# Column tiles for the product of probabilities with values and ones, in an adaLN transformer layer on eight cores

## The chip, the cores and the metric

The kernel runs on one Trainium2 chip, the same program on its 8 cores. Each core computes one of the 8 batch elements; the cores exchange nothing. The metric is device time in microseconds (us) of the slowest core. Most executions of a kernel agree within 0.3%.

## The reference, cut to what matters

One layer on `x` of shape (8, 2048, 1024): an attention half and a feed-forward half, each with a layer norm whose scale, shift and gate come from a small vector `c`.

```python
h = _layernorm(x) * (1 + ca) + sa
# attention: 16 heads of 64, 2048 tokens, after another layer norm with ln_gamma, ln_beta
q, k, v = (x @ Wq, x @ Wk, x @ Wv)            # each split into 16 heads of 64
scores  = einsum('bhqd,bhkd->bhqk', q * scale, k * scale)     # scale**2 = 1/8
weights = softmax(scores, axis=-1)
out     = einsum('bhqk,bhkd->bhqd', weights, v)
x = x + ga * (out.reshape(b, s, 1024) @ Wo)
h = _layernorm(x) * (1 + cb) + sb
x = x + gb * ternary_linear(quantised(h))
```

The softmax is `exp(s - bound)` divided by its sum over the keys. The change is in the product of the exponentials with `v`, and in the sum that they are divided by.

## The kernel before, in words

There is no scheduler. Each engine has its own instruction list, written by hand; semaphores (`s_qk`, `s_exp`, `s_pv`, `s_o`, ...) connect them, and SBUF and PSUM addresses are fixed. There are three stages: the layer norm with the first projections (to about 152 us of the profiled span), the attention (152 to 709 us), and the output projection with the feed-forward half (to the end). The change touches the attention alone.

**The attention in steps.** Work goes in 512 steps `s`. A step covers one head of a pair of heads, a block of 512 queries and two tiles of 128 keys (`j` and `j + 8`). Eight steps are one *block* `h` (64 in all): one head with one query block.

- TensorE `qk(s)` makes two scores tiles, 128 keys x 512 queries each (L832, L833). The contraction is over 64 rows, so the two products sit in the upper and lower half of the array's rows (*row tiles*) and run together.
- ScalarE applies `Exp` to both, 128 x 1024 elements in one instruction (L447), and writes bf16 probabilities into `pr`, a ring of 7.
- TensorE `pv(s)` multiplies both halves of `pr` with the values (L842). The stationary tile is 128 keys x 128 columns of `vt`: per pair of heads `vt` holds 64 value columns of one head, 64 columns of ones, 64 value columns of the other. A slice of 128 columns thus yields 64 rows of weighted values and 64 rows that all hold the sum of the probabilities. All 16 products of a block add up in PSUM bank 6.
- VectorE `head_out` copies the 64 value rows out (L585) and transposes the 64 rows of sums (L586), then takes reciprocals and multiplies (L591 to L601).

**TensorE's order.** It is the loop over `m` (L916), two steps each; four `m` make a block, `b = m % 4`. Each begins with a wait for ScalarE (`s_exp`) and two `qk`. Then come:

- `b = 0`: the last two `pv` of the block before (4 matmuls), and `fill` 0 to 2, three of the eight matmuls of a projection for the next pair of heads (L862);
- `b = 1`: `fill` 3 and 4, then `norm` (L872), which waits for `head_out` of the block before (`s_o`) since it writes the same PSUM bank 6, then `fill` 5 to 7;
- `b = 2`: three `pv` (6 matmuls); in blocks 0 to 15 also half of `values` (L883, four matmuls of 256 columns);
- `b = 3`: in blocks 0 to 15 the other half of `values`; in nine later blocks a `spread` (L897, L901: small f32 products); then three `pv`.

`fill` and `norm` stop after block 57 and 58. `fill`, `norm`, `values` and `pv` use the whole array. VectorE has further work in blocks 18 to 62 (sums of modulation weights, gates, unpacking of ternary weights).

Of the kernel before, what the change touches and what calls it, by code (L numbers as in the profile page):

```python
# [24 lines left out]
def build_nc():  # L25
# [16 lines left out]
    def sb(name, shape, dt, kb):  # L42
        return nc.alloc_sbuf_tensor_at(name, shape, dt, offset=BASE + int(kb * KB)).ap()
# [26 lines left out]
    pr = sb("pr", [128, 7, 1024], BF16, 160)  # L70
# [24 lines left out]
    def small(name, shape, dt):  # L95
        n = int(np.prod(shape[1:])) * (2 if dt == BF16 else 4)
        t = sb(name, shape, dt, cur[0] / KB)
        cur[0] += -(-n // 32) * 32
        return t

    onesf = small("onesf", [128, 128], F32)
    onesb = small("onesb", [128, 128], BF16)
# [40 lines left out]
    PS = nc.psum_tensor("PS", [128, 8, 512], F32).__enter__()  # L143
# [66 lines left out]
    with nc.Block() as blk:  # L210
# [551 lines left out]
        def _(t):  # L762

            t.wait_ge(s_scb, 1)
            for n in range(16):
                t.wait_ge(d_w[n % 12], 16 * (n // 12 + 1))
                for c in range(2):
                    ins = t.matmul(PS[:, 2 * (n // 8) + c, :], scb[:, n % 8, :],  # L768
                                   wst[n % 12][:, c * 512:(c + 1) * 512],
                                   start=(n % 8 == 0), stop=(n % 8 == 7))  # L770
# [13 lines left out]
            for b in range(4):  # L784
                t.wait_ge(s_x2, b + 1)
                c = slice(b * 512, (b + 1) * 512)
                if b > 0:
                    t.wait_ge(s_sqr, (0, 2, 4, 5)[b])
                for j in range(2 if b < 2 else 1):
                    for k in range(FC):  # L790
                        ins = t.matmul(PS[:, j, :], wqk[:, 0, 1 - j, k, :], x2T[:, k, c],  # L791
                                       start=(k == 0), stop=(k == FC - 1))
# [43 lines left out]
            def pv(s):  # L836
                p, hd, j = s // 64, (s // 8) % 2, s % 8
                vt = vt0 if p < 4 else vt1
                m = slice(64 * hd, 64 * hd + 128)
                for h in range(2):  # L840
                    c = slice(512 * h, 512 * h + 512)
                    ins = t.matmul(PS[:, 6, :], vt[:, j + 8 * h, p % 4, m],  # L842
                                   pr[:, s % 7, c], start=(j == 0 and h == 0),
                                   stop=(j == 7 and h == 1))
                ins.then_inc(s_pv, 1)

            def fill(u, ks):
# [68 lines left out]
            for m in range(NS // 2):  # L916
                h, b = m // 4, m % 4
                t.wait_ge(s_exp, 2 * m + 1)
                for s in (2 * m + 2, 2 * m + 3):
                    if 2 < s < NS:  # L920
                        qk(s)
                if b == 0:
                    if h == 0:
                        t.wait_ge(s_vl, 4)
                    else:
                        pv(8 * h - 2)
                        pv(8 * h - 1)
                    fill(h, range(0, 3))
                elif b == 1:
                    fill(h, range(3, 5))  # L930
                    norm(h - 1)
                    fill(h, range(5, 8))
                elif b == 2:
                    if h >= 1:
                        t.wait_ge(s_o, h)
                        if unit(h - 1) is not None:
                            t.wait_ge(s_nm, norms_before(h - 1) + 1)
                    for s in range(8 * h, 8 * h + 3):
                        pv(s)
                    values(h, range(0, 4))  # L940
                else:
                    values(h, range(4, 8))
                    spread(h)
                    for s in range(8 * h + 3, 8 * h + 6):
                        pv(s)
# [4 lines left out]
            for k in range(NT + 4):  # L950
                if k < NT:
# [6 lines left out]
                    for c in range(2):  # L958
                        for d in range(NP):
                            ins = t.matmul(PS[:, 2 * (k % 2) + c, :],  # L960
                                           attn[:, d, k * 128:(k + 1) * 128],
                                           wop[:, d, c * 512:(c + 1) * 512],
                                           start=(d == 0), stop=(d == NP - 1))
                    ins.then_inc(s_wop, 1)
                if k >= 4:
# [8 lines left out]
                    for c in range(2):  # L974
                        for f in range(FC):
                            ins = t.matmul(PS[:, 4 + 2 * (i % 2) + c, :], qT[:, i % 4, f, :],  # L976
                                           wtf[:, f, c * 512:(c + 1) * 512],
                                           start=(f == 0), stop=(f == FC - 1))
# [35 lines left out]
```

## Time and profile before

| | us |
|---|---|
| median of 3 runs | 860.47 (859.38 to 867.7) |
| profiled execution | 857.77 |
| its span on the slowest core (core 5) | 856.0 |
| other cores | 851.3 to 854.3 |

The profile is of one execution on the slowest core. Busy times of TensorE are of modelled ends: a matmul of 512 columns is shown as 0.38 us long, though the next one starts 0.22 us after it. So the start times are read here. PEld is the load of a matmul's stationary tile. Where several instructions of one kind follow each other, a timeline row merges them, with their count; the start of the next row then tells how long they took.

### The profile page before, as it was taken

The numbers are of one execution on the slowest core, as the hardware profiler recorded it, in microseconds if no ns is written. First come the engines' busy times: TensorE is split into PE (matmuls) and PEld (weight loads), VectorE is DVE, ScalarE is ACT, GpSimd is POOL, SyncE is SP. The second block draws the span as 40 slices with busy tenths as digits, with TensorE's granted clock in tenths as the row PEclk, the third lists the DMA queues.
The fourth block names the chain that finished last, engine by engine and source line by source line (L and its number), as shares of the span: only waits on it lengthen the run. The fifth ranks groups of instructions, "written<-read, shape, count | busy, mean of one in ns | idle before, by whom it ended". The sixth has DMA issues, their size and how long they took to land.

```text
span 856.0 us, 12486 instructions; the slowest of 8 cores (851.3 to 856.0 us)
## 1 busy us (share of the span) xinstructions
PE 740.1 (86%) x3552; PEld 261.9 (31%) x3552; DVE 537.5 (63%) x947; ACT 656.7 (77%) x724; POOL 121.2 (14%) x158
## 2 busy tenths in 40 slices
PE   0850797999999999999999999999999878879877
PEld 0320343333333323333223232323232223334322
DVE  6176843445555446666676767667665546688885
ACT  1015783799999999999988899999999993545542
POOL 2030100110010011111012012002000201332231
PEclk9985898999999999999999999999999999989998
DMA  7999343030020024234226224344210441445644
GB/s 219 304 279 154 50 69 77 12 36 7 17 32 13 16 62 84 84 93 84 78 71 129 60 69 83 69 78 90 80 42 13 168 127 50 111 137 175 157 87 172
DMA packets 85251, 79.99 MB, mean 93 GB/s; under 512 B 63296, under 2 KB 71488, under 8 KB 85184
## 3 DMA queue, kind: packets, MB, share of 16 engines
q1 hardware_dynamic: 59024, 46.16, 21.5%
q0 software_dynamic: 26160, 33.04, 17.2%
q8 instruction: 30, 0.49, 0.2%
q14 instruction: 37, 0.30, 0.1%
HBM read 60.31 MB, written 8.39 MB: 80 GB/s over the span
## 4 chain that ended last, share of the span: by engine, by line
PE 64%; DVE 13%; DMA 7%; ACT 6%; issue 6%; DVEq 1%; SPq 1%; ACTq 0%; POOL 0%; POOLq 0%
PE PS L842 26%; PE PS L832 15%; PE PS L862 11%; DMA x2T<-yr 3%; PE PS L872 3%; DVE hr L752 2%; DVE hr L755 2%; DVE x L722 2%; PE PS L768 2%; ACT jkb L455 2%; DMA wst<-wmod 2%; PE PS L883 2%; DMA xt<-x 2%; PE PS L791 1%; ACT pr L447 1%
## 5 line engine op out<-in xcount | busy, mean ns | idle before, releaser
L447 ACT ACTIVATE pr<-PS,negB 128x1024 bf16<-128x1024 f32 x512 | 529.2, 1120 | 28.9 <-PE PS L833 22.6
L842 PE MATMUL PS<-pr,vt 128*128 128x512 bf16 x1024 | 255.1, 382 | 0.2 <-DVE nq L644 0.2
L842 PEld LDWEIGHTS PS<-pr,vt 128*128 128x128 bf16 x1024 | 86.8, 98 | 152.4 <-issue 76.7
L862 PE MATMUL PS<-x2T,wqk 128*128 128x512 bf16 x464 | 128.8, 380 | 0.6 <-DVE vt L632 0.6
L585 DVE COPY ot<-PS 64x512 f32<-64x512 f32 x64 | 44.1, 688 | 119.5 <-PE PS L842 119.1
L832 PE MATMUL PS<-q_sw,k_sw 64*128 64x512 bf16 x256 | 77.2, 382 | 5.4 <-ACT pr L447 5.4
L832 PE MATMUL PS<-q_st,k_st 64*128 64x512 bf16 x256 | 77.1, 380 | 4.6 <-ACT pr L447 3.7
L833 PE MATMUL PS<-q_st,k_st 64*128 64x512 bf16 x256 | 77.4, 383 | 0.0
L833 PE MATMUL PS<-q_sw,k_sw 64*128 64x512 bf16 x256 | 77.3, 381 | 0.0
L976 PE MATMUL PS<-wtf,qT 128*128 128x512 bf16 x256 | 61.0, 395 | 17.9 <-DVE x L729 17.9
L960 PE MATMUL PS<-wop,attn 128*128 128x512 bf16 x256 | 59.0, 386 | 7.0 <-DVE x L722 7.0
L328 POOL TENSOR_TENSOR gsq<-gpr,halfc 128x1 f32<-128x1 f32 x32 | 18.2, 569 | 327.0 <-DVE gpr L574 326.9
L862 PEld LDWEIGHTS PS<-x2T,wqk 128*128 128x128 bf16 x464 | 40.2, 97 | 59.7 <-issue 25.5
L455 ACT ACTIVATE jkb<-x 128x1024 bf16<-128x1024 f32 x16 | 16.9, 1057 | 54.2 <-DVE x L722 54.2
L366 POOL TENSOR_TENSOR x<-x,gbias 128x1024 f32<-128x1024 f32 x16 | 37.7, 2354 | 119.1 <-DVE hr L755 119.1
L791 PE MATMUL PS<-x2T,wqk 128*128 128x512 bf16 x48 | 15.8, 498 | 42.4 <-DVE x2T L514 42.4
L768 PE MATMUL PS<-wst,scb 128*128 128x512 f32 x64 | 29.6, 625 | 24.5 <-DMA wst<-wmod 24.5
L586 DVE STREAM_TRANSPOSE rt<-PS 64x512 f32<-64x512 f32 x64 | 45.7, 714 | 0.9
L780 PE MATMUL PS<-wv,x2T 128*128 128x512 bf16 x192 | 43.0, 379 | 0.0
L976 PEld LDWEIGHTS PS<-wtf,qT 128*128 128x128 bf16 x256 | 25.1, 101 | 53.2 <-issue 27.6
L318 POOL DMA_DIRECT2D wst<-wmod x32 | 19.5, 610 | 147.9 <-DVE macc L612 119.3
L960 PEld LDWEIGHTS PS<-wop,attn 128*128 128x128 bf16 x256 | 25.1, 99 | 39.3 <-issue 10.8
(120 smaller groups left out, 802.5 us busy)
## 6 DMA issues: line engine op xcount, KB each, us to landing
wst<-wmod POOLq DMA_DIRECT2D x32, 512.0 KB, 3.9
wst<-wmod SPq DMA_DIRECT2D x16, 512.0 KB, 19.5
xr<-x SPq DMA_DIRECT2D x16, 512.0 KB, 3.5
out<-x SPq DMA_DIRECT2D x16, 512.0 KB, 3.4
xt<-x SPq DMA_DIRECT2D x8, 512.0 KB, 12.8
xt<-x POOLq DMA_DIRECT2D x8, 512.0 KB, 12.8
q_sw<-q_st SPq DMA_DIRECT2D x64, 64.0 KB, 2.0
wos<-wo POOLq DMA_DIRECT2D x8, 512.0 KB, 5.0
```

The lines of the kernel that those rows point to most:

```text
L366: g.tensor_tensor(x1[:, k % 7, :], x1[:, k % 7, :], gbias[:, :], ALU.add).then_inc(s_xg, 1)
L447: a.activation(pr[:, s % 7, :], bank2(2 * (s % 3)), AF.Exp, bias=negB[:, 4 * (p % 2) + qb:4 * (p % 2) + qb + 1], scale=0.125).then_inc(s_e ...
L585: v.tensor_copy(ot[val, o, :], PS[val, 6, :])
L586: v.transpose(rt[val, o, :], PS[den, 6, :]).then_inc(s_o, 1)
L768: ins = t.matmul(PS[:, 2 * (n // 8) + c, :], scb[:, n % 8, :], wst[n % 12][:, c * 512:(c + 1) * 512], start=(n % 8 == 0), stop=(n % 8 == 7))
L780: ins = t.matmul(PS[:, bank, :], x2T[:, k, i * 128:(i + 1) * 128], wvh[:, k, :], start=(k == 0), stop=(k == FC - 1))
L832: t.matmul(PS[:, b, :], ke, qe, start=True, stop=True)
L833: t.matmul(PS[:, b + 1, :], ko, qo, start=True, stop=True, tile_position=(64, 0)).then_inc(s_qk, 1)
L842: ins = t.matmul(PS[:, 6, :], vt[:, j + 8 * h, p % 4, m], pr[:, s % 7, c], start=(j == 0 and h == 0), stop=(j == 7 and h == 1))
L862: ins = t.matmul(PS[:, 7, :], wqk[:, up % 2, w, k, :], x2T[:, k, ub * 512:(ub + 1) * 512], start=(k == 0), stop=(k == 7))
L960: ins = t.matmul(PS[:, 2 * (k % 2) + c, :], attn[:, d, k * 128:(k + 1) * 128], wop[:, d, c * 512:(c + 1) * 512], start=(d == 0), stop=(d = ...
L976: ins = t.matmul(PS[:, 4 + 2 * (i % 2) + c, :], qT[:, i % 4, f, :], wtf[:, f, c * 512:(c + 1) * 512], start=(f == 0), stop=(f == FC - 1))
```

## The change

Each full-array matmul of `pv` becomes two matmuls of 64 stationary columns each, on the same moving data. The first has 64 value columns and writes the 64 PSUM rows of the values; the second has 64 columns of `onesb`, a 128 x 128 tile of ones that is there already for `norm`, and writes the 64 rows of the sums. The two lie in different halves of the array's columns (*column tiles*): each has tile size 128 x 64, one at column 0, the other at column 64. Which half is which swaps with the head, as before. PSUM bank 6 gets the same content. The semaphore increment moves to the second one of the last pair. All else stays: `vt` still holds its ones, and the lists of the other engines are the same, row for row.

```diff
             def pv(s):
                 p, hd, j = s // 64, (s // 8) % 2, s % 8
                 vt = vt0 if p < 4 else vt1
-                m = slice(64 * hd, 64 * hd + 128)
+                val, den = ((slice(0, 64), slice(64, 128)), (slice(64, 128), slice(0, 64)))[hd]
                 for h in range(2):
                     c = slice(512 * h, 512 * h + 512)
-                    ins = t.matmul(PS[:, 6, :], vt[:, j + 8 * h, p % 4, m],
-                                   pr[:, s % 7, c], start=(j == 0 and h == 0),
-                                   stop=(j == 7 and h == 1))
+                    a, z = (j == 0 and h == 0), (j == 7 and h == 1)
+                    t.matmul(PS[val, 6, :], vt[:, j + 8 * h, p % 4, 128 * hd:128 * hd + 64],
+                             pr[:, s % 7, c], start=a, stop=z)
+                    ins = t.matmul(PS[den, 6, :], onesb[:, 0:64], pr[:, s % 7, c],
+                                   start=a, stop=z)
                 ins.then_inc(s_pv, 1)
```

TensorE's list before, from `pv` at `b = 2` of block 1 to `pv` at `b = 3` (L842 is `pv`, L883 `values`, L832 and L833 `qk`):

```order
L842 MATMUL PS<-pr,vt_48 128x512 [waits s_o,s_nm]
L842 MATMUL PS<-pr,vt_48 128x512 x5
L883 MATMUL PS<-wv_105,x2T 128x256 [waits s_fe]
L883 MATMUL PS<-wv_105,x2T 128x256 x3
L832 MATMUL PS<-q_st,k_st 128x512 [waits s_exp,s_d_swq1]
L833 MATMUL PS<-q_sw,k_sw 128x512
L832 MATMUL PS<-q_st,k_st 128x512
L833 MATMUL PS<-q_sw,k_sw 128x512
L883 MATMUL PS<-wv_105,x2T 128x256 x4
L842 MATMUL PS<-pr,vt_48 128x512 x6
```

The same place with the change, from the last pair at `b = 2` to the first at `b = 3` (L843 is the product with the values, L845 with the ones, L885 `values`):

```order
L843 MATMUL PS<-pr,vt_48 64x512
L845 MATMUL PS<-pr,onesb 64x512
L885 MATMUL PS<-wv_105,x2T 128x256 [waits s_fe]
L885 MATMUL PS<-wv_105,x2T 128x256 x3
L832 MATMUL PS<-q_st,k_st 128x512 [waits s_exp,s_d_swq1]
L833 MATMUL PS<-q_sw,k_sw 128x512
L832 MATMUL PS<-q_st,k_st 128x512
L833 MATMUL PS<-q_sw,k_sw 128x512
L885 MATMUL PS<-wv_105,x2T 128x256 x4
L843 MATMUL PS<-pr,vt_48 64x512
L845 MATMUL PS<-pr,onesb 64x512
```

Where `pv` stood beside `values` with the array in one mode, the array now goes from column tiles to the whole array behind `b = 2`, and from the whole array to column tiles inside `b = 3`.

At `b = 0`, with the change, `pv` ends and `fill` begins (L864 is `fill`, L874 `norm`):

```order
L843 MATMUL PS<-pr,vt_48 64x512
L845 MATMUL PS<-pr,onesb 64x512
L864 MATMUL PS<-x2T,wqk 128x512 [waits s_d_qk1,s_fe,s_vl]
L864 MATMUL PS<-x2T,wqk 128x512 x2
L832 MATMUL PS<-q_st,k_st 128x512 [waits s_exp]
L833 MATMUL PS<-q_sw,k_sw 128x512
L832 MATMUL PS<-q_st,k_st 128x512
L833 MATMUL PS<-q_sw,k_sw 128x512
L864 MATMUL PS<-x2T,wqk 128x512 x2
L874 MATMUL PS<-sq,onesb 128x512 [waits s_o,s_sqr]
```

Here too the mode now changes between `pv` and `fill`, where it did not; `norm` with its wait for `head_out` stands behind that place.

## Rows read from the trace of the kernel before

**Rows 1.** The page, part 1: span; busy us, share of span, instructions.

```profile
span 856.0 us, 12486 instructions; the slowest of 8 cores (851.3 to 856.0 us)
...
PE 740.1 (86%) x3552; PEld 261.9 (31%) x3552; DVE 537.5 (63%) x947; ACT 656.7 (77%) x724; POOL 121.2 (14%) x158
```

**Rows 2.** Chain that ended last, within 298.4 to 438.6, then 656 to 707.

```profile
by line: PE PS L842 45.6%; PE PS L832 26.0%; PE PS L862 22.2%; PE PS L872 4.6%; issue 1.0%; PE PS L883 0.4%; PE PS L833 0.4%
...
by line: PE PS L842 39.3%; PE PS L832 24.6%; ACT pr L447 23.1%; issue 4.5%; PE PS L897 2.1%; PE PS L833 1.6%; DVE rt L586 1.4%; DVE nq L644 1.4%; DVE ot L585 1.4%; PE PS L872 0.8%; ACTq L444 0.2%; ACTq L446 0.1%; DVEq L582 0.0%; DVEq L643 0
```

**Rows 3.** Windows of single blocks: busy us (instructions), granted clock, DMA share, GB/s.

```profile
225.94:235.00 9.06, 9.01 (x52) 3.28 (x50) 4.46 (x10) 8.48 (x8) 0.79 (x2) 1.00 0.06 15
405.70:413.90 8.20, 8.15 (x43) 2.51 (x43) 6.17 (x9) 8.17 (x9) 0.56 (x1) 1.00 0.27 74
438.60:449.30 10.70, 9.15 (x46) 2.95 (x45) 9.13 (x14) 8.44 (x10) 0.93 (x3) 1.00 0.21 64
665.60:673.60 8.00, 6.15 (x35) 1.88 (x34) 4.32 (x5) 8.00 (x10) 2.56 (x6) 1.00 0.78 265
```

**Rows 4.** Timeline of block 29, 407.0 to 411.4: start, us, engine, line, operation.

```profile
407.04 0.39 PE L832 MATMUL PS<-q_sw,k_sw 64*128 64x512 bf16 x1
407.04 0.39 PE L833 MATMUL PS<-q_st,k_st 64*128 64x512 bf16 x1
...
407.26 0.38 PE L832 MATMUL PS<-q_sw,k_sw 64*128 64x512 bf16 x1
407.27 0.38 PE L833 MATMUL PS<-q_st,k_st 64*128 64x512 bf16 x1
...
407.57 1.04 PE L842 MATMUL PS<-pr,vt 128*128 128x512 bf16 x4
...
408.45 0.81 PE L862 MATMUL PS<-x2T,wqk 128*128 128x512 bf16 x3
408.72 0.68 DVE L585 COPY ot<-PS 64x512 f32<-64x512 f32 x1 [0.75 <-PE PS L842]
...
409.19 0.39 PE L832 MATMUL PS<-q_sw,k_sw 64*128 64x512 bf16 x1
...
409.42 0.72 DVE L586 STREAM_TRANSPOSE rt<-PS 64x512 f32<-64x512 f32 x1
...
409.73 0.60 PE L862 MATMUL PS<-x2T,wqk 128*128 128x512 bf16 x2
410.36 0.10 PEld L872 LDWEIGHTS PS<-sq,onesb 128*128 128x128 bf16 x1 [0.52 <-issue]
410.39 0.38 PE L872 MATMUL PS<-sq,onesb 128*128 128x512 bf16 x1
```

**Rows 5.** Timeline of block 8 around `values`: 225.9 to 227.8, then 232.6 to 234.5.

```profile
225.94 0.61 PE L883 MATMUL PS<-wv,x2T 128*128 128x256 bf16 x4
226.38 1.46 PE L842 MATMUL PS<-pr,vt 128*128 128x512 bf16 x6
...
232.62 1.47 PE L842 MATMUL PS<-pr,vt 128*128 128x512 bf16 x6
233.93 0.60 PE L883 MATMUL PS<-wv,x2T 128*128 128x256 bf16 x4
```

**Rows 6.** Timeline of the f32 `spread` of 1 column each, and what follows it.

```profile
458.84 1.59 PE L901 MATMUL PS<-onesf,macc 128*128 128x1 f32 x13
460.29 1.02 PE L842 MATMUL PS<-pr,vt 128*128 128x512 bf16 x4
```

**Rows 7.** Waits in 656 to 707: who for whom, us, times, longest.

```profile
PE PS L832 <- ACT pr L447: 9.1, 11, 1.4
```

## The prediction

> **What bounds the kernel now.** I read the page's totals first [rows 1]: TensorE is busy for 86% of the span, ScalarE for 77%. An average over unlike stages says little, so the chain of waits of the attention comes next. In 298.4 to 438.6 us it runs over TensorE alone: `pv`, `qk`, `fill`, `norm` and 1% issue time [rows 2]. Not a step of `Exp` is on it, although ScalarE is almost as full: a block takes 8.20 us with ScalarE busy for 8.17 of them, while blocks of the same 8 exponentials that do not wait for TensorE take 8.00 [rows 3]. So what TensorE does in a row is the time there, with 0.2 us of ScalarE's slack per block below it. In blocks 0 to 15 TensorE has `values` besides and a block takes 9.06 us, with ScalarE busy for 8.48 [rows 3]: TensorE's time again. Around blocks 33 to 37, 43 to 47, 57 and 58 blocks are longer; the one at 438.6 takes 10.70 us with VectorE busy for 9.13 [rows 3]: VectorE sets the end there. From block 59 on `fill` and `norm` are gone, TensorE is busy for 6.15 of 8.00 us [rows 3], ScalarE is on the chain with 23% [rows 2] and TensorE waits for it [rows 7]: some 1.85 us of slack in each of the last blocks.
>
> So TensorE's cost in about 58 of 64 blocks counts, except where another wait hides it. Each matmul's price is its start-to-start time [rows 4]: four `pv` take 407.57 to 408.45, 0.22 us each. A pair of row tiles takes the same: 407.04 to 407.26, and its second half starts within 0.01 us of the first. **A change of mode** costs extra: from the second pair at 407.27 to `pv` at 407.57 are 0.30 to 0.31 us, 0.09 more than without; the step back, from the last `fill` (408.45 + 2 x 0.216 = 408.88) to `qk` at 409.19, is 0.31 as well. Between `pv` and `fill`, or `values` and `pv`, there is no such step: six `pv` from 232.62 to `values` at 233.93 are 1.31 us, 0.218 each, and four `values` to `pv` 225.94 to 226.38, 0.11 each [rows 5]. The first matmul after a change takes 0.01 more than the others (0.226 against 0.216), so I put a change of mode at 0.10 us.
>
> **The change, part by part.**
>
> *Twice as many matmuls, in pairs.* 1,024 matmuls become 1,024 pairs. The nearest row is the pair of row tiles, which costs what one full matmul costs [rows 4]: 0 extra. The other end is 0.01 per pair, the spacing 0.226 if it stayed for every pair: 10.2 us. I take 0, since both kinds show 0.226 for the first and the full kind falls to 0.216 after it.
>
> *New changes of mode at `values`.* Blocks 0 to 15 get two each, behind `pv` at `b = 2` and ahead of it at `b = 3`; `qk` to `pv` and back was a change before and stays one. 16 x 2 x 0.10 = **3.2 us**, on the path. Ends: 0, if a step between whole array and column tiles is free, and 3.2.
>
> *New changes of mode from `pv` to `fill`.* 57 of them, but TensorE has a wait right behind: two `fill` from 409.73 should end at 410.16, and `norm` starts at 410.39 [rows 4], 0.2 us late. It waits for `head_out`, whose transpose ends at 409.42 + 0.72 = 410.14, plus 0.2 for semaphore and load. `head_out` itself starts when `pv` ends, so this path does not contain the new step. The 0.10 goes into the 0.2: **0**. If that cover were gone it would be 57 x 0.10 = 5.7 us.
>
> *New changes of mode from `spread` to `pv`.* 9 x 0.10 = 0.9, in blocks where VectorE sets the end in part: I take **0.5**.
>
> *Loads at the start of each group of `pv`.* There are 192 groups (63 at `b = 0`, 64 each at `b = 2` and 3, one at the end). Inside a group a load runs under the matmul before it; at a change of mode it can't. The two new loads have 64 columns each instead of 128. From below: half of the visible step from load to matmul, 0.03 us (410.36 to 410.39 [rows 4]), saves 0.015 x 192 = 3 us. From above: f32 loads of 128 columns, the only ones here that do not hide, come every 0.11 us (458.84 to 460.29 over 13 [rows 6]); 64 columns at that rate are 0.056, both one after the other 0.11, so 0.08 more than now: 15.5 us. I take one load at that rate, with the other beside it as row tiles have it: 0.056 - 0.03 = 0.025, less the 15 groups of the last five blocks that ScalarE covers: 177 x 0.025 = **4.4 us**. The Trainium skill ("TensorEngine Tiling (Array Packing)", Restrictions) speaks against the change here: column tiling switches off the fast weight load. No run here shows that; without the rule I would halve the term, and the sum would be 5.9.
>
> *Sum.* 3.2 + 0.5 + 4.4 = 8.1 us. Against the profiled execution: 857.77 + 8.1 = 865.9. That execution lies 2.7 below the median of the runs shown, so on their scale 860.47 + 8.1 = 868.6, and I forecast **869**. Both unknown prices at their upper ends and the cover gone would give 3.2 + 0.9 + 15.5 + 10.2 + 5.7 = 35.5, or 896; the lower ends -3, or 857.
>
> Nothing is removed from any other engine; VectorE, ScalarE, POOL and the queues have the same lists, and `head_out` waits for the same count.
>
> **The rivals.**
>
> *A. The halves run one after the other.* Then each pair is 0.43 us. Both read the same 128 partitions of `pr`, which row tiles do not, so no row excludes it. 1,024 x 0.216 = 221, less 4 x 1.85 of slack: 860.5 + 214 + 8 = about 1,080. Against it: 0.01 us between row tiles' starts. The Trainium skill ("TensorE: Matmul & The Clock Gate", Measured speedup vs the span model) has three column tiles at 2.38 times the speed of one after another, which speaks against A; read as 0.13 of a matmul for each added tile, an estimate, it gives 29 us more, 889 before the other terms. No run here shows either yet.
>
> *B. Loads in column tiles do not hide under matmuls.* Two column tiles share all rows. If a load must wait for the matmul in flight in the same rows, each pair pays 0.03 to 0.056: 31 to 57 us, 895 to 925 with the rest. Against it: whole-array loads share the rows as well and hide. The same page of the Trainium skill (What overlaps and what doesn't) lets a load overlap a matmul only in other row groups, which would be B; the trace of the whole array contradicts it as far as it goes.
>
> *C. Going between row tiles and column tiles is free, and only the whole array needs the change.* Then it ends on the other side. Each block from 17 on loses five changes of mode (one at `b = 0`, two each at `b = 2` and 3), 0.5 us, but ScalarE's 8.00 us is the floor: 0.2 gained in some 32 blocks, 6.4. Blocks 0 to 15 lose three and gain two: 0.1 x 16 = 1.6. In the ten blocks that VectorE holds perhaps 2 more. 860.5 - 10 = 850. It decides as soon as `qk` to `pv` comes under 0.25 us. For it: both are tiles of a part of the array. Against it: the part changes in shape, from 64 rows x 128 columns to 128 x 64.
>
> *D. The change costs nothing:* no step between column tiles and whole array, loads as before. 860 to 862.
>
> **How the numbers follow.** Forecast's mechanism 0.65, A 0.07, B 0.08, C 0.06, D 0.14. The range leaves out A, C and nearly all of B: **859 to 890**. The forecast's own spread is about 862 to 886. A measurement of this kernel tells 1%, 8.6 us, from no change; the forecast's 8.1 lies on that mark, and a little over half of its spread is above it. Slower by over 1%: 0.36 + 0.15 = 0.51. Within 1%: 0.29 + 0.14 = 0.43. Faster: 0.06.
>
> **What would show it.** In the new timeline: starts of a pair within 0.01 us and pairs 0.216 apart (A: 0.43; B: 0.25 or more); `qk` to `pv` 0.31 to 0.34 (C: under 0.25); `pv` to `values` and `values` to `pv` 0.1 longer each, blocks 0 to 15 at 9.06 + 0.2 + 0.08 = 9.34 us, steady blocks at 8.20 + 0.08 = 8.28; `norm`'s lateness down from 0.2 to 0.1; ScalarE, VectorE and the stages outside the attention as before. A granted clock under the 1.00 of these blocks [rows 3] would make the prediction wrong from outside it, as would a steady block at 8.00.

## The result, and the profile after

The changed kernel took a median of 875.28 us (864.84 to 875.91, 4 runs), the kernel before 859.92 (857.23 to 867.7, 4 runs); the ratio is 1.0156, with a 95% interval of 1.0104 to 1.0208. The ratios and intervals here and below leave out executions in which one die is over 1% longer than the other at a lower clock, or which are over 1.5% above the fastest, so they are not the quotients of the medians. The forecast was 869, range 859 to 890: slower, as forecast, and inside the range. But the 15 us between the medians are not what the code costs. The experiments put that at 5.9 us; the rest goes with a lower granted clock on two of the eight cores in three of those four runs, and the experiments show that it comes to the kernel before as well.

Both parts stand in the profile after. First its cores (span, mean granted clock):

```profile
core 0: 859.3 us, clock 0.967
core 1: 856.9 us, clock 0.968
core 2: 874.4 us, clock 0.937
core 3: 873.3 us, clock 0.937
core 4: 860.3 us, clock 0.950
core 5: 859.6 us, clock 0.950
core 6: 860.4 us, clock 0.964
core 7: 857.5 us, clock 0.963
```

Six cores took 856.9 to 860.4 us, some 5 us more than the eight of before (851.3 to 856.0). Cores 2 and 3 took 14 us more than those, and the slowest core is the time. Windows of core 2 (us; busy us of PE, PEld, DVE, ACT, POOL with counts; granted clock, DMA share, GB/s) say where:

```profile
65.00:95.00 30.00, 3.11 (x8) 1.20 (x9) 24.83 (x52) 15.89 (x29) 3.20 (x1) 0.50 0.93 159
97.10:150.00 52.90, 51.26 (x196) 21.02 (x195) 26.80 (x69) 37.34 (x66) 1.76 (x2) 0.81 0.49 66
160.00:194.00 34.00, 33.43 (x197) 10.93 (x197) 11.71 (x22) 25.01 (x24) 3.59 (x6) 0.81 0.17 23
238.10:247.42 9.32, 9.32 (x67) 3.28 (x66) 4.57 (x10) 8.40 (x8) 0.79 (x2) 1.00 0.06 16
329.90:338.13 8.23, 8.23 (x59) 2.65 (x61) 4.05 (x9) 8.18 (x10) 0.88 (x2) 1.00 0.27 80
```

In 97 to 194 us the granted clock was 0.81 of full speed; the first 60 us of that lie ahead of the attention, whose first `Exp` starts at 156.7 us on this core, and there the two kernels are alike. From 200 us on it is 1.00 and the rows can be held against those of before. An early block takes 9.32 us where it took 9.06, a steady one 8.23 where it took 8.20 by its window [rows 3]; from one exponential to the same one of the next block it is 8.235 against 8.185. ScalarE bounds the attention no more than it did: the chain of waits in 321.6 to 453 us still runs over TensorE alone:

```profile
by line: PE PS L843 45.8%; PE PS L832 25.7%; PE PS L864 23.6%; PE PS L874 4.1%; PE PS L845 0.6%; PE PS L833 0.4%; issue 0.0%
```

Now the timeline of block 8 after `values`, TensorE alone (start, us, line, operation):

```profile
238.10 0.61 PE L885 MATMUL PS<-wv,x2T 128*128 128x256 bf16 x4
238.64 0.40 PE L843 MATMUL PS<-pr,vt 128*64 128x512 bf16 x1
238.64 0.40 PE L845 MATMUL PS<-pr,onesb 128*64 128x512 bf16 x1
238.88 0.38 PE L843 MATMUL PS<-pr,vt 128*64 128x512 bf16 x1
238.88 0.38 PE L845 MATMUL PS<-pr,onesb 128*64 128x512 bf16 x1
...
239.74 0.38 PE L843 MATMUL PS<-pr,vt 128*64 128x512 bf16 x1
239.75 0.38 PE L845 MATMUL PS<-pr,onesb 128*64 128x512 bf16 x1
240.06 0.39 PE L832 MATMUL PS<-q_st,k_st 64*128 64x512 bf16 x1
...
240.29 0.38 PE L832 MATMUL PS<-q_st,k_st 64*128 64x512 bf16 x1
...
240.59 0.40 PE L843 MATMUL PS<-pr,vt 128*64 128x512 bf16 x1
...
246.03 0.38 PE L845 MATMUL PS<-pr,onesb 128*64 128x512 bf16 x1
246.34 0.61 PE L885 MATMUL PS<-wv,x2T 128*128 128x256 bf16 x4
```

Two things are to be read here. The halves of a pair start within 0.01 us of each other, and the pairs follow at 0.215 (238.88 to 239.74 over four): a pair costs what one full matmul cost [rows 4]. And four `values` to `pv` take 238.10 to 238.64, 0.54, where they took 0.44 [rows 5]: the new change of mode, 0.10. The other one, from the last pair to `values` at 246.34, takes 0.31 where it took 0.22 [rows 5]. The first pair takes 0.24, where the first matmul took 0.226.

The third place is `norm`, ahead of block 29 of the same core:

```profile
423.15 0.38 PE L845 MATMUL PS<-pr,onesb 128*64 128x512 bf16 x1
...
423.46 0.82 PE L864 MATMUL PS<-x2T,wqk 128*128 128x512 bf16 x3
423.64 0.68 DVE L585 COPY ot<-PS 64x512 f32<-64x512 f32 x1 [0.80 <-PE PS L845]
...
424.34 0.72 DVE L586 STREAM_TRANSPOSE rt<-PS 64x512 f32<-64x512 f32 x1
...
424.76 0.60 PE L864 MATMUL PS<-x2T,wqk 128*128 128x512 bf16 x2
425.28 0.10 PEld L874 LDWEIGHTS PS<-sq,onesb 128*128 128x128 bf16 x1 [0.41 <-issue]
425.31 0.38 PE L874 MATMUL PS<-sq,onesb 128*128 128x512 bf16 x1
```

`pv` to `fill` (423.15 to 423.46, 0.31) is now a change of mode too; in the kernel before, four `pv` to `fill` took 0.22 each [rows 4]. From the copy of `head_out` to `norm` are 1.67 us, as before (408.72 to 410.39 [rows 4]); `norm` is late by 0.12 (424.76 + 0.43 = 425.19, start 425.31) where it was late by 0.23. The wait shrank by what was put in ahead of it.

### The profile page after: what moved, and what is told of

Its sections match the earlier page's. It is cut to its first block, busy times and chain, and to the rows that moved or that the text cites. A ratio compares the mean times of both kernels' runs of the same rounds, so it can differ in the third digit from the quotient of the medians.

```text
span 874.4 us, 14534 instructions; the slowest of 8 cores (856.9 to 874.4 us)
## 1 busy us (share of the span) xinstructions
PE 771.9 (88%) x4576; PEld 274.9 (31%) x4576; DVE 537.1 (61%) x947; ACT 657.3 (75%) x724; POOL 121.4 (14%) x158
## 4 chain that ended last, share of the span: by engine, by line
PE 71%; DVE 12%; ACT 5%; issue 5%; DMA 4%; DVEq 1%; SPq 1%; ACTq 0%
PE PS L843 26%; PE PS L832 15%; PE PS L864 12%; PE PS L780 5%; PE PS L768 4%; DVE hr L752 2%; DVE hr L755 2%; DVE x L722 2%; PE PS L874 2%; ACT jkb L455 2%; DMA wst<-wmod 2%; PE PS L885 2%; DMA x2T<-yr 2%; PE PS L791 2%; ACT pr L447 2%
## 5 line engine op out<-in xcount | busy, mean ns | idle before, releaser
L843 PE MATMUL PS<-pr,vt 128*64 128x512 bf16 x1024 | 261.5, 389 | 0.3 <-DVE nq L644 0.3
L845 PE MATMUL PS<-pr,onesb 128*64 128x512 bf16 x1024 | 261.6, 389 | 0.0
L843 PEld LDWEIGHTS PS<-pr,vt 128*64 128x64 bf16 x1024 | 98.1, 110 | 149.3 <-issue 83.7
L864 PE MATMUL PS<-x2T,wqk 128*128 128x512 bf16 x464 | 130.6, 384 | 0.6 <-DVE vt L632 0.6
L845 PEld LDWEIGHTS PS<-pr,onesb 128*64 128x64 bf16 x1024 | 98.2, 110 | 0.0
L832 PE MATMUL PS<-q_sw,k_sw 64*128 64x512 bf16 x256 | 77.5, 383 | 5.3 <-ACT pr L447 5.3
L832 PE MATMUL PS<-q_st,k_st 64*128 64x512 bf16 x256 | 78.3, 386 | 4.0 <-ACT pr L447 3.6
L833 PE MATMUL PS<-q_sw,k_sw 64*128 64x512 bf16 x256 | 78.5, 386 | 0.0
L833 PE MATMUL PS<-q_st,k_st 64*128 64x512 bf16 x256 | 77.7, 384 | 0.0
L864 PEld LDWEIGHTS PS<-x2T,wqk 128*128 128x128 bf16 x464 | 35.7, 97 | 70.9 <-issue 50.9
L768 PE MATMUL PS<-wst,scb 128*128 128x512 f32 x64 | 33.8, 700 | 25.3 <-DMA wst<-wmod 25.3
L780 PE MATMUL PS<-wv,x2T 128*128 128x512 bf16 x192 | 52.0, 437 | 0.0
```

Of the source, the lines that this page charges most:

```text
L780: ins = t.matmul(PS[:, bank, :], x2T[:, k, i * 128:(i + 1) * 128], wvh[:, k, :], start=(k == 0), stop=(k == FC - 1))
L832: t.matmul(PS[:, b, :], ke, qe, start=True, stop=True)
L833: t.matmul(PS[:, b + 1, :], ko, qo, start=True, stop=True, tile_position=(64, 0)).then_inc(s_qk, 1)
L843: t.matmul(PS[val, 6, :], vt[:, j + 8 * h, p % 4, 128 * hd:128 * hd + 64], pr[:, s % 7, c], start=a, stop=z)
L845: ins = t.matmul(PS[den, 6, :], onesb[:, 0:64], pr[:, s % 7, c], start=a, stop=z)
L864: ins = t.matmul(PS[:, 7, :], wqk[:, up % 2, w, k, :], x2T[:, k, ub * 512:(ub + 1) * 512], start=(k == 0), stop=(k == 7))
```

## The experiments

The time is that of the slowest core, and in every kernel timed here a pair of neighbouring cores often has a mean clock near 0.94 where the others have 0.96, and is some 14 us longer. The last column therefore gives, over all timed executions, the mean span of the cores whose mean clock was 0.955 or more, with the standard error and their number. The kernel before was run beside each group.

| kernel | median us (runs) | ratio, 95% interval | span of cores at full clock |
|---|---|---|---|
| before, beside e1 to e4 | 868.56 (35) | | 852.5 +- 0.2 (206) |
| e1, the change again | 874.65 (12) | 1.0063 (0.9995 to 1.0131) | 858.4 +- 0.3 (66) |
| e2, before again | 857.69 (12) | 0.9946 (0.9888 to 1.0005) | 852.7 +- 0.3 (80) |
| e3, column tiles in blocks 0 to 15 | 873.26 (13) | 1.0057 (0.9991 to 1.0122) | 857.7 +- 0.3 (78) |
| e4, column tiles in blocks 16 to 63 | 871.2 (12) | 1.0047 (0.9983 to 1.0111) | 854.1 +- 0.3 (64) |
| before, beside e5 to e8 | 858.61 (17) | | 852.7 +- 0.2 (110) |
| e5, before with `fill` moved | 861.81 (7) | 0.9915 (0.9888 to 0.9942) | 844.4 +- 0.4 (38) |
| e6, the change with `fill` moved | 870.33 (12) | 1.0091 (1.0045 to 1.0138) | 854.5 +- 0.3 (68) |
| e7, the change, `values` in one piece | 867.5 (6) | 1.0111 (1.0052 to 1.0171) | 856.5 +- 0.4 (42) |
| e8, both products in one half (no sums) | 1,086.35 (1) | | 1,066.8 to 1,070.0 (6) |

**e1 and e2: is it the code or the clock?** No edit; the change and the kernel before, each once more.

> The change as it was measured, unaltered, five more times. In the profile the six cores whose TensorE clock was not lowered took 856.9 to 860.4 us, the eight cores before 851.3 to 856.0; two cores had a granted clock of 0.81 from 35 to 194 us, of which the first 120 us lie ahead of the attention, and took 873 to 874. Theory K (code and clock apart): the code costs 6 us, and executions without a lowered clock take about 864 to 866 beside 858 to 860 before, 1.006 to 1.008; executions in which some cores have a lower clock come as often with the kernel before. Rival T (column tiles bring the lower clock on): most executions at about 875, 1.015 to 1.02, with some pair of cores at a mean clock near 0.94, and nearly none of this in the unchanged kernel.

> The kernel before, unaltered, timed against itself: the control. Theory K: ratio 1.00, and executions with a pair of cores at a mean clock near 0.94 (about 868 us and more) as often as in the run of the change beside it. Rival T: ratio 1.00 and hardly any such execution, while the change beside it has them in most.

Of the stretch of 35 to 194 us that e1's expectation puts at 0.81, 65 to 95 us are at 0.50, as the windows above show. On cores at full clock the change costs 858.4 - 852.5 = 5.9 us, 0.7%. On cores with a mean clock of 0.93 to 0.945 it is 871.7 (14 cores) against 866.7 (60): 5.0. The time itself says the same where no core was under 0.955: 861.95 to 864.84, mean 863.1, for the change (4 executions) and 854.93 to 861.9, mean 857.9, for the kernel before (29), 5.2 apart. The e1 interval of 0.9995 to 1.0131 holds that and doesn't exclude 0. Pairs with a mean clock under 0.95: with column tiles (the first four runs, e1, e3, e4, e6, e7) 63 of 236, 27%; without (before, e2, e5) 67 of 284, 24%. Rival T, by which the kernel before would have nearly none, falls. A smaller effect of the change on the clock is not excluded: at least one such pair stands in 42 of 59 executions with column tiles and in 40 of 71 without, 71% and 56%, a difference of 15 points that is uncertain by 8. The telling case is in the profile of e2, the kernel before, whose core 4 has the same stretch as core 2 above:

```profile
97.10:145.00 47.90, 47.90 (x184) 19.84 (x183) 23.89 (x59) 36.15 (x64) 1.75 (x2) 0.81 0.44 62
150.00:190.00 40.00, 39.43 (x178) 13.54 (x176) 14.36 (x28) 26.89 (x27) 5.18 (x10) 0.81 0.05 12
200.00:300.00 100.00, 99.43 (x543) 36.30 (x541) 52.13 (x97) 93.64 (x89) 5.27 (x10) 1.00 0.11 17
```

In all seven profiles with such a pair (after, e2, e3, e4, e6, e7, e8) the slowest core has 0.80 or 0.81 in 97 to 190 us, from well ahead of the attention, so in none of them did a column tile of that execution set it off. e2's own ratio, 0.9946 for a kernel against itself, is what the mixture of cores alone can do to a ratio. What lowers the clock was not tried.

**e3 and e4: where the 5.9 us are.** One condition in `pv`, here for e3 against the kernel before, cut (e4 has `s >= 128`):

```diff
+                if s < 128:
+                    val, den = ((slice(0, 64), slice(64, 128)), (slice(64, 128), slice(0, 64)))[hd]
...
+                else:
+                    m = slice(64 * hd, 64 * hd + 128)
...
```

> Column tiles in blocks 0 to 15 alone, the 128-column product in the other 48. Theory K, from the two traces: those blocks go from 9.055 to 9.32 us (two changes of mode at values, 0.19, and 0.05 for first pairs, and the rest), the others stay at 8.19; 16 x 0.26 = 4.2 us, ratio 1.005. Rival V (the values changes of mode are not what costs there, the pairs are): 16 of 64 blocks carry a quarter of the cost, 1.5 us, 1.002.

> Column tiles in blocks 16 to 63 alone. Theory K: blocks 0 to 15 stay at 9.055 us, steady later blocks go from 8.185 to 8.235; 42 x 0.05 = 2 us, ratio 1.002. Rival V: three quarters of the cost, 4.5 us, 1.005.

By spans e3 costs 5.2 us and e4 1.6, together 6.8 where the whole costs 5.9 (each difference is uncertain by 0.4). The traces split it more sharply. From the first `Exp` of block 0 to that of block 16 (medians of the cores not slowed there) it is 146.0 us before, 150.0 with the change, 150.0 in e3 and 145.9 in e4; from there to block 59 it is 367.5, 369.6, 367.4 and 369.4. So 4.0 us lie in the first 16 of the 64 blocks and about 2 in the others, and the two parts add up; what e3's 5.2 has beyond that lies outside these blocks. In the profiles, blocks 6 to 10 of e3 take 9.32 us and its blocks 18 to 22 mostly 8.18 to 8.22; in e4 the same blocks take 9.06 and mostly 8.22 to 8.27. Rival V, by which cost goes with the number of pairs and these 16 blocks carry a quarter of it, falls.

**e5 and e6: is the change of mode from `pv` to `fill` free, or hidden?** One matmul of `fill` goes from behind `norm` to ahead of it, in the kernel before and in the changed one:

```diff
-                    fill(h, range(3, 5))
+                    fill(h, range(3, 6))
                     norm(h - 1)
-                    fill(h, range(5, 8))
+                    fill(h, range(6, 8))
```

> The kernel before, with one matmul of fill moved from behind norm to ahead of it (three ahead, two behind, instead of two and three). Theory K (norm's wait for head_out is 0.21 us of TensorE's time per block, and one matmul of 0.216 fits in it): blocks 0 to 15 from 9.055 to 8.85 us, steady later blocks from 8.185 to ScalarE's floor near 8.0; 16 x 0.2 + 30 x 0.18 = 8.6 us, 0.990. Rival W (the wait only moves: pv at b = 2 then waits for the reduction behind norm): 0 to 2 us, 0.998 to 1.000.

> The changed kernel with the same move of one matmul of fill. Theory K (with column tiles half of norm's wait, 0.1 us, is used up by the change of mode from pv to fill, which the wait hides): it gains only what is left of the wait, 0.11 us: blocks 0 to 15 from 9.32 to 9.21, steady later blocks from 8.235 to 8.12. So the distance between e5 and this is 0.36 us per early block (0.26 without the move) and 0.12 per steady one (0.05 without): about 10 us in place of 6. Rival H (the change of mode from pv to fill costs nothing in itself): the same gain as e5, and the distance stays 6.

Blocks by their windows, an early and a steady one, first of e5 and then of e6:

```profile
223.00:231.88 8.88, 8.82 (x51) 3.22 (x51) 4.33 (x9) 8.36 (x9) 0.79 (x2) 1.00 0.05 12
302.50:310.50 8.00, 8.00 (x42) 2.50 (x43) 4.72 (x8) 8.00 (x9) 1.49 (x4) 1.00 0.30 84
```

```profile
237.60:246.85 9.25, 9.09 (x66) 3.48 (x65) 4.39 (x10) 8.36 (x8) 0.79 (x2) 1.00 0.05 13
328.60:336.77 8.17, 8.01 (x58) 2.86 (x61) 3.91 (x8) 8.15 (x10) 1.02 (x3) 1.00 0.28 81
```

In the kernel before the wait is worth 852.7 - 844.4 = 8.3 us (8.6 expected): the steady block of the window reaches ScalarE's 8.00 with ScalarE busy for all of it. In the changed kernel the same move brings 858.4 - 854.5 = 3.9 us, from two groups of runs. The distance between them is 10.1 us in place of 5.9 (10 expected). The timeline above shows the step from `pv` to `fill` at 0.31 us in place of 0.22, so the change of mode has a price, and it was `norm`'s wait that paid it. Rival H falls. But the 10.1 is not that price alone, and that it met the 10 expected is in part luck. Rival W is not nothing: e6's blocks miss the expected 9.21 and 8.12 by 0.04 and 0.05, over 58 blocks some 2 to 3 us (an estimate), and its timeline has the second `qk` pair to `pv` at `b = 2` at 0.35 us rather than 0.31. `pv` there comes right behind the reduction that follows `norm`, which it waits for:

```profile
366.55 0.69 DVE L644 TENSOR_REDUCE nk<-PS 128x1 f32<-128x512 f32 x1 [0.84 <-PE PS L874]
...
367.04 0.38 PE L833 MATMUL PS<-q_sw,k_sw 64*128 64x512 bf16 x1
...
367.39 0.38 PE L843 MATMUL PS<-pr,vt 128*64 128x512 bf16 x1
```

e5 is faster than both kernels: 844.4 us on its cores at full clock. Its ratio to the kernel before, 0.9915 (0.9888 to 0.9942), says the same but rests on two executions, and its median of 861.81 is that of executions with a slowed pair.

**e7: the price of one change of mode.** `values` stands in one piece behind `pv` at `b = 2`:

```diff
-                    values(h, range(0, 4))
+                    values(h, range(0, 8))
                 else:
-                    values(h, range(4, 8))
```

> The changed kernel with all eight matmuls of values at b = 2, behind pv, and none ahead of pv at b = 3. Theory K (each change of mode between whole array and column tiles costs 0.10 us): one of the two changes per early block goes, 16 x 0.10 = 1.6 us less than the change, so blocks 0 to 15 at 9.22. Rival U (the cost of blocks 0 to 15 is in the pairs and loads, which stay): 9.32 as before.

858.4 - 856.5 = 1.9 us less (uncertain by 0.5, from two groups of runs; 1.6 expected), and the early block's window is 9.21 where it was 9.32: 0.11 for one change of mode less. Rival U falls.

```profile
237.80:247.01 9.21, 9.21 (x69) 3.35 (x69) 4.64 (x10) 8.29 (x9) 0.79 (x2) 1.00 0.05 14
```

**e8: the size of rival A.** The product with the ones goes to the value rows, on top of the values. The rows of the sums stay unwritten, so the output is not the layer's:

```diff
-                             pr[:, s % 7, c], start=a, stop=z)
-                    ins = t.matmul(PS[den, 6, :], onesb[:, 0:64], pr[:, s % 7, c],
-                                   start=a, stop=z)
+                             pr[:, s % 7, c], start=a, stop=False)
+                    ins = t.matmul(PS[val, 6, :], onesb[:, 0:64], pr[:, s % 7, c],
+                                   start=False, stop=z)
```

> The changed kernel with both products of a pair in the same column half: the product with the ones adds into the value rows, so the sums and what is divided by them are not those of the reference. Rival A's size, on purpose: if two matmuls in the same half run one after the other, each pair takes 0.43 us in place of 0.216 and the time goes up by 1024 x 0.216 = 221, less some 7 in the last blocks: about 1,075 to 1,085. Theory K expects that. If it is much less, the pair's 0.216 does not come from the halves running side by side.

Six cores took 1,066.8 to 1,070.0 us, 210 us more than the changed kernel's (214 expected); the execution's 1,086.35 is that of a pair of cores at 0.954. The timeline has the two products 0.215 to 0.24 apart:

```profile
421.89 0.40 PE L843 MATMUL PS<-pr,vt 128*64 128x512 bf16 x1
422.13 0.38 PE L845 MATMUL PS<-pr,onesb 128*64 128x512 bf16 x1
422.34 0.38 PE L843 MATMUL PS<-pr,vt 128*64 128x512 bf16 x1
422.56 0.38 PE L845 MATMUL PS<-pr,onesb 128*64 128x512 bf16 x1
```

So a second matmul of 64 columns in the same half costs 0.215 us, as a full one does; the doubled count is free in the change because the halves are in different column tiles.

## Why the prediction was right, and where it was off

- *TensorE bounds the attention.* Held: the chain is as it was, and what was put into TensorE's row came out block by block.
- *Pairs at no extra cost.* Held: 0.215 per pair, 0.01 between the halves. Rival A is seen at its price in e8, rival B at none: the loads of the next pair start with the matmuls of this one, whose rows they share, and pairs stay 0.215 apart:

```profile
420.76 0.38 PE L843 MATMUL PS<-pr,vt 128*64 128x512 bf16 x1
420.77 0.11 PEld L843 LDWEIGHTS PS<-pr,vt 128*64 128x64 bf16 x1
...
420.98 0.38 PE L843 MATMUL PS<-pr,vt 128*64 128x512 bf16 x1
```

- *Two changes of mode per early block, 0.10 each, 3.2 us.* Held: 0.10 in the timeline, 0.11 in e7; 16 x 2 x 0.105 = 3.4.
- *`pv` to `fill` hidden by `norm`'s wait.* Held: the wait went from 0.23 to 0.12 while the step grew by 0.09, and e6 against e5 shows a price once the cover is gone, together with rival W's.
- *Loads at the start of a group, 4.4 us.* Off in size: the first pair takes 0.24 against 0.226, so 0.014 per group, not 0.025: 177 x 0.014 = 2.5. e4 has 129 of these groups, 1.8 by this size, and measured 1.6 by spans and about 2 by traces. That it is the load was only argued. The Trainium skill ("TensorEngine Tiling (Array Packing)", Restrictions) takes the fast weight load away from column tiles. The page of the profile agrees in direction: the new loads take longer for half the columns:

```profile
L843 PEld LDWEIGHTS PS<-pr,vt 128*64 128x64 bf16 x1024 | 98.1, 110 | 149.3 <-issue 83.7
...
L864 PEld LDWEIGHTS PS<-x2T,wqk 128*128 128x128 bf16 x464 | 35.7, 97 | 70.9 <-issue 50.9
```

  Under a matmul of 215 ns that costs nothing, so only the start of a group shows it. The 2.5 lies near the half of the term, 2.2, that the prediction kept for the case without that rule; its price per group, one load at the f32 rate, was too high.
- *`spread` to `pv`, 0.5 us.* Not to be seen in blocks 32 to 37, with five of the nine: they took 57.6 us where they took 57.3, the 0.05 per block that steady ones have too. Blocks 56 to 58, with two more, took 26.8 where they took 26.3, some 0.4 over what three steady blocks add; whether that is this step was not tested.
- *Rivals C and D.* `qk` to `pv` takes 0.30 (240.29 to 240.59) and the way back 0.31 (239.75 to 240.06), as before, so no change of mode became free and C falls. The new steps at 0.10 are against D.

The sum was 8.1 us; with the sizes measured it is 3.4 + 2.5 = 5.9, which is what the cores at full clock show. So the mechanism was right and its sum a little high. That the measured 1.0156 lies over the 1% mark is luck: the code's own 0.7% belongs to the prediction's "within 1%" (0.43), not to its "slower by over 1%" (0.51), and the other 9 us or so came with the clock, which the prediction did not have. It took one run's spread of 859.38 to 867.7 as it stood, and did not ask why one of three runs was 8 us longer. Three of four runs of the changed kernel had a pair of cores with a lowered clock; of the kernel before, the one at 867.7 has the time of such a run, but its cores are not on record. The 0.3% within which most executions are said to agree at the start does not hold in these groups: 82 of 130 had a pair of cores under 0.95, which was mostly some 14 us, 1.6%, longer.

## What to carry to other kernels

Price a change of tile shape on TensorE by its steps between modes, not by the number of matmuls: here 1,024 extra matmuls cost nothing, and 32 steps of 0.1 us more than half of the whole. Before you count a new step, look behind it for a wait that already stands there; and before you accept such a wait, see whether work from behind it fits in, since one matmul moved by one place was worth more (8.3 us) than the whole change cost. On all eight cores, compare cores at the same granted clock before you read a median.

## What was not expected of the hardware

The granted clock of 0.81 came mostly to pairs of neighbouring cores: in the profile after, cores 2 and 3 had a mean of 0.937 while 0 and 1 of the same die had 0.967. It is neither of the two levels, 0.50 (1.2 GHz) and 1.00 (2.4 GHz), that the windows above show. In 8 of 130 executions, of both kernels, all four cores of a die had a mean under 0.9, and these took 922 to 960 us; in four of them all four were at 0.80 to 0.82. The Trainium skill ("TensorE: Matmul & The Clock Gate", Part 1) has a limiter that takes a whole die to 13/16, which is the 0.81. Those four executions agree with it in level and reach; the pairs do not, as the six other cores of the profile after had 0.98 to 1.00 in 100 to 190 us, and there the measurement decides. On core 2 the stretch ended at 194 us, during the attention, with TensorE busy on both sides of it. It costs such a core about 14 us. Where the stretch falls matters: cores 4 and 5 of the profile after had 0.81 in 780 to 850 us, and at 860.3 and 859.6 us were hardly longer than the others. What sets it off was not found.
